# Merging the heads of a block-sparse attention layer: earlier merging, batched closing, more banks, one store a group

## The chip, the core and the metric

The kernel runs on one core of a Trainium2 chip as one program. The metric is the device time of an execution in microseconds; the profile is one execution recorded by the hardware profiler, with times in microseconds (us) from the span's start unless they are marked ns. The engines are PE (TensorE), DVE (VectorE), ACT (ScalarE), POOL (GpSimd) and SP, which here only issues transfers.

## The reference

Four sublayers run one after the other on 4096 tokens of width 256: block-sparse attention, a mixture of experts, a token mixer with an MLP, and a second mixture of experts. Each adds its input and normalises the rows. Only the end of the first sublayer and the start of the second matter here:

```python
x = _layernorm(x + _L0_attn_ref(x, ...), axis=-1)   # 16 heads of 16; blocks of 64 tokens
x = _layernorm(x + _L0_ffn_ref(x, ...), axis=-1)    # router, 8 experts (top 2), and a shared expert
```

In the attention a block of 64 queries looks at the first and last block and at its three neighbours; the first and the last block look at all tokens. The softmax's division by its sum comes after the product with the values.

## The kernel before

`attend` handles the 16 heads as eight pairs, in order. A pair takes 24 steps: 16 band steps (four blocks of queries each, i = 0 to 15) and 8 full steps (i = 16 to 23, for the first and the last block). In each step PE makes scores, ACT exponentials, and PE products with the values one step later. The maxima that the softmax subtracts are made 12 steps ahead by PE and DVE (`maximum`); PE turns them into rows (`kind == "t"`), DVE copies a row out (L806) and POOL sends it by a transfer into the query tile (`lay_row`, L916), five of them for each pair (h = 0 to 4). PE waits for row h = 4 (`row_there`, in `scores`) before step i = 16.

A result n (17 for each pair: 16 of two token tiles, the 16th of one, and a last one for the two end blocks) is copied by ACT from PSUM to `raw`, turned by PE, and copied by ACT to `context`, [128 tokens, 33 tiles, 16 heads, 17], where the 17th column is the softmax's sum (`keep`, which counts `kept`).

Only when the last pair (p = 7) has given its result n are the 16 heads of its two tiles merged: DVE inverts the sums (L816), POOL (or, for results 8 to 15, DVE, L822) multiplies by the inverses into `scaled` (L930), and POOL adds the layer's input `hidden` (L934), which SP loads into two buffers. DVE takes mean and variance (`measure`, L831, L834), ACT the root (L707), DVE the inverse and shift (L839, L841); then ACT (L713) and DVE (L847) normalise rows in place. PE turns them (`turn_rows`, L643) into two PSUM banks, and ACT and DVE copy these to `xT` (L381). SP stores each group of four tiles (512 KB), once to `rows` and once to the upper half of `part`, the residual of the next sublayer (L486). SP waits for all stores, and then all engines meet at the end of the block.

POOL's program runs in order: in the last pair the merges stand between the row transfers, `{2: range(3), 3: range(3, 4), 4: range(4, DB)}`, so results 0 to 2 follow row h = 2, result 3 follows row 3, and the others row 4.

The next block, `route`, loads weights on SP's queue (`prefetch`, 8 MB, beside 1 MB of its own), computes the router on DVE and the shared expert on PE, ACT and POOL, and stores its output `y`, two buffers of 512 KB, on SP's queue (L1231). ACT waits in `take` (L1365) until the store of two groups before has landed.

Of the kernel before, what the change touches and what calls it, by code (L numbers as in the profile page):

```python
# [13 lines left out]
P = 128  # L14
T = 4096
# [218 lines left out]
def attend(nc, qk_d, v_d, hs, ident, out_d, also_d, xT):  # L234
# [21 lines left out]
    BY_POOL = 8  # L256
    INVERSES = 4
    with ExitStack() as ctx:
# [14 lines left out]
        inv_sum = [m.sb(f"inv_sum{i}", [P, 2, H]) for i in range(INVERSES)]  # L273
        scaled = [m.sb(f"scaled{i}", [P, D]) for i in range(2)]
        hidden = [m.sb(f"hidden{i}", [P, 2, D]) for i in range(2)]
        part = [m.sb(f"part{i}", [P, 2, 6]) for i in range(2)]
# [15 lines left out]
        hidden_in = [m.sem(f"hidden_in{i}") for i in range(2)]  # L292
        ends_joined, inverted, by_pool, by_dve, added = (m.sem(a) for a in (
            "ends_joined", "inverted", "by_pool", "by_dve", "added"))
        eps_set, parted, aggregated, std_done, inv_done, shift_done = (m.sem(a) for a in (
            "eps_set", "parted", "aggregated", "std_done", "inv_done", "shift_done"))
        normed = {by: m.sem(f"normed_by_{by}") for by in ("dve", "act")}
        row_turned, row_copied, stored = m.sem("row_turned"), [m.sem(f"row_copied{i}") for i in range(2)], m.sem("stored")
# [66 lines left out]

        def before(n):

            return 2 * n if n < DB else ENDS

        def products(n, j):  # L370

            t = tiles_of(n).start + j
            return (scaled[t % 2][:, :].rearrange("p (h d) -> p h d", h=H), context[:, t, :, 0:HD],
                    inv_sum[n % INVERSES][:, j, :].rearrange("p (h a) -> p h a", a=1).broadcast_to([P, H, HD]))

        def copy_rows(eng, copy, n):

            eng.wait_ge(row_turned, n + 1)
            turned = m_ps[n % 2][:, :].rearrange("p (f t) -> p f t", f=KD)
            tiles = tiles_of(n)  # L380
            ins = copy(xT[:, :, tiles.start * P:tiles.stop * P], turned[:, :, 0:width(n) * P])  # L381
            ins.then_inc(row_copied[n % 2], 1)


        rows = context[:, :, :, :].rearrange("p n h d -> p n (h d)")[:, :, 0:D]


        INVERT_AT = [n + 4 for n in range(DB)] + [None]
        MULTIPLY_AT = {n: n + 8 for n in range(BY_POOL, DB)}
        MEASURE_AT = [12, 13, 14, 14] + [n + 11 for n in range(4, DB + 1)]  # L390
        FIRST_ROOTS = 13
        ROOTS = [(0, FIRST_ROOTS)] + [(n, n + 1) for n in range(FIRST_ROOTS, OUTS)]
        NORM_BY = {"dve": (1, 3, 5, 7, 9, 11, 13), "act": (0, 2, 4, 6, 8, 10, 12, 14, 15, 16)}
        NORMED = {n: (by, i + 1) for by, own in NORM_BY.items() for i, n in enumerate(own)}

# [20 lines left out]
        def _(sp):  # L416
# [50 lines left out]
            def load_hidden(n):  # L467
                if n >= 2:

                    sp.wait_ge(added, before(n - 1))  # L470
                to = hidden[n % 2]
                if n < DB:
                    first = BLK + 2 * n * P
                    sp.dma_start(to[:, 0:width(n), :], hs[first:first + width(n) * P, :].rearrange("(n p) d -> p n d", p=P)
                                 ).then_inc(hidden_in[n % 2], 16)
                else:
                    sp.dma_start(to[0:BLK, 0, :], hs[0:BLK, :]).then_inc(hidden_in[n % 2], 16)
                    sp.dma_start(to[BLK:P, 0, :], hs[T - BLK:T, :]).then_inc(hidden_in[n % 2], 16)
# [2246 lines left out]
```

## Time and profile before

| | us |
|---|---|
| median of 3 runs | 1901.97 (1901.92 to 1911.2) |
| the profiled execution | 1901.66 |
| its span | 1899.9 |
| PE, DVE, ACT, POOL busy | 1638.9, 1167.5, 917.8, 606.7 |

Most of the span belongs to other stages. The stage in question is the end of `attend`, from about 550 to 642 us. A row of a timeline gives start, duration, engine and line; the bracket is the idle time before it and what ended that.

### The profile page before, as it was taken

Reading aid. Unit: us, or ns where it says so; the run is one execution under the profiler, and the core shown is the slowest. Engines: PE = TensorE matmul, PEld = TensorE weight load, DVE = VectorE, ACT = ScalarE, POOL = GpSimd, SP = SyncE. Lnnn points to the kernel's source line nnn. Section 1 sums busy time; section 2 is a strip of 40 time slices with the busy share of each in tenths; the row PEclk is TensorE's granted clock in tenths of the full one; section 3 lists DMA queues with packets and bytes.
Section 4 is the critical chain, followed back from the end, with each engine's and each line's share of the span. In section 5 each row is a group of like instructions: output and inputs, shape, how many; then the busy total and the mean of one; then the engine's idle time right before and its main releaser. Section 6 shows DMA issues by size and latency. Waiting matters only on the chain. (4 is left out here: it accounts for less than half of the span.)

```text
span 1899.9 us, 35587 instructions
## 1 busy us (share of the span) xinstructions
PE 1638.9 (86%) x12958; PEld 1371.9 (72%) x12958; DVE 1167.5 (61%) x2479; ACT 917.8 (48%) x2013; POOL 606.7 (32%) x561
## 2 busy tenths in 40 slices
PE   5778999999996588799999498899993699999991
PEld 4666777777774378688888255589982599999991
DVE  4556777766776567465555388676666555555543
ACT  3305777787776463343333266554430244444433
POOL 1340000000025274577766235333320313322111
PEclk9889999999998698999999699999996699999996
DMA  5788433333302920234444531001114223333314
GB/s 184 255 176 105 82 60 65 63 67 76 92 13 77 327 74 34 54 64 73 73 69 71 123 86 45 1 1 45 45 67 155 42 68 97 94 95 82 81 16 177
DMA packets 143784, 164.90 MB, mean 87 GB/s; under 512 B 70794, under 2 KB 115968, under 8 KB 143616
## 3 DMA queue, kind: packets, MB, share of 16 engines
q1 hardware_dynamic: 107968, 111.60, 21.8%
q0 software_dynamic: 28544, 47.35, 11.7%
q10 hardware_dynamic: 7104, 3.67, 1.3%
q8 instruction: 109, 1.79, 0.4%
q14 instruction: 59, 0.48, 0.1%
HBM read 104.75 MB, written 61.08 MB: 87 GB/s over the span
## 5 line engine op out<-in xcount | busy, mean ns | idle before, releaser
L798 DVE TENSOR_REDUCE att_neg_max<-att_m_ps 128x1 f32<-128x320 f32 x496 | 216.3, 487 | 107.9 <-PE att_m_ps L518 105.5
L1897 PE MATMUL silu_h_ps<-silu_xT,silu_w_part 128*128 128x320 f32 x1536 | 236.5, 312 | 0.9 <-DVE silu_xT L1993 0.9
L1897 PEld LDWEIGHTS silu_h_ps<-silu_xT,silu_w_part 128*128 128x128 f32 x1536 | 227.0, 189 | 2.1 <-DVE silu_xT L1993 1.3
L518 PE MATMUL att_m_ps<-att_k,att_q 96*128 96x384 f32 x496 | 182.1, 381 | 10.5 <-DMA att_q<-qk 7.6
L1862 POOL DMA_INDIRECT summed<-silu_y,all_table x40 | 63.5, 1588 | 256.1 <-DVE silu_y L2033 151.1
L916 POOL DMA_DIRECT2D att_q<-att_max_row x40 | 20.1, 504 | 381.8 <-DVE att_max_row L806 379.9
L1623 POOL DMA_INDIRECT part<-layer_xT,all_table x72 | 118.6, 1648 | 60.1 <-DVE layer_xT L1744 53.4
L518 PEld LDWEIGHTS att_m_ps<-att_k,att_q 96*128 96x128 f32 x496 | 94.3, 190 | 41.3 <-issue 17.6
L1909 PE MATMUL silu_y_ps<-silu_w_part,silu_h_part 128*128 128x256 f32 x960 | 116.5, 283 | 2.2 <-DVE silu_w_part L2009 2.2
L1909 PEld LDWEIGHTS silu_y_ps<-silu_w_part,silu_h_part 128*128 128x128 f32 x960 | 115.9, 192 | 2.5 <-DVE silu_w_part L2009 2.5
L1652 PE MATMUL gelu_h_ps<-gelu_wu_part,gelu_xT 128*128 x402 | 110.1, 409 | 2.7 <-DVE gelu_wu_part L1751 2.5
L1678 PE MATMUL gelu_y_ps<-gelu_wd_high_part,gelu_hT 128*128 x512 | 108.3, 295 | 2.6 <-DVE gelu_hT L1766 2.5
L737 ACT ACTIVATE att_prob_g<-att_s_ps 128x512 f32<-128x512 f32 (+1 forms) x128 | 75.2, 587 | 56.6 <-PE att_s_ps L567 54.6
L2495 PEld LDWEIGHTS mlp_y_ps<-layer_wm_part,mlp_h_part 128*128 128x128 f32 x768 | 96.8, 194 | 7.2 <-DVE mlp_h_part L2580 5.5
L2495 PE MATMUL mlp_y_ps<-layer_wm_part,mlp_h_part 128*128 128x256 f32 x768 | 98.6, 286 | 3.8 <-DVE mlp_h_part L2580 3.8
L2550 POOL TENSOR_TENSOR mlp_h_part<-mlp_h,mlp_h_part 128x512 fp32r<-128x512 f32 x48 | 62.1, 1294 | 122.2 <-DVE mlp_h_part L2577 122.2
L2483 PE MATMUL mlp_h_ps<-mlp_n_part,layer_wf_part 128*128 128x512 f32 x384 | 95.9, 398 | 4.0 <-DVE mlp_n_part L2560 4.0
L2005 DVE TENSOR_TENSOR silu_h<-silu_gate,silu_h_ps 128x320 f32<-128x320 f32 x128 | 61.9, 484 | 60.9 <-ACT silu_gate L1954 60.6
L1954 ACT ACTIVATE silu_gate<-silu_h_ps 128x320 f32<-128x320 f32 x128 | 56.1, 438 | 80.9 <-PE silu_h_ps L1897 80.1
L727 ACT ACTIVATE att_prob_f<-att_s_ps 128x1024 f32<-128x1024 f32 x64 | 65.6, 1024 | 54.4 <-PE att_s_ps L553 54.4
L740 ACT ACTIVATE att_prob_b<-att_s_ps 128x512 f32<-128x512 f32 (+1 forms) x128 | 74.8, 584 | 34.9 <-PE att_s_ps L577 32.7
L800 DVE TENSOR_REDUCE att_chunk_max<-att_m_ps 128x1 f32<-128x512 f32 x128 | 84.7, 688 | 8.8 <-PE att_m_ps L522 7.7
(313 smaller groups left out, 4004.5 us busy)
## 6 DMA issues: line engine op xcount, KB each, us to landing
experts_w<-in_dram SPq DMA_DIRECT2D x24, 1024.0 KB, 8.0
qk<-qkv_part POOLq DMA_DIRECT2D x32, 512.0 KB, 3.6
att_k<-qk SPq DMA_DIRECT2D x192, 64.0 KB, 2.3
att_q<-qk SPq DMA_DIRECT2D x168, 64.0 KB, 3.6
v<-qkv_v POOLq DMA_DIRECT2D x8, 544.0 KB, 4.9
att_v<-v SPq DMA_DIRECT2D x8, 544.0 KB, 5.3
qkv_x<-in_dram SPq DMA_DIRECT2D x8, 512.0 KB, 6.2
rows<-att_context SPq DMA_DIRECT2D x8, 512.0 KB, 5.4
```

The source lines that it names most:

```text
L518: nc.tensor.matmul(bank[:, 0:2 * LOCAL].rearrange("p (a n) -> p a n", a=2), q[b][0:MROW, x, :], local_and_global(b, x), start=True, stop=T ...
L737: nc.scalar.activation(prob_g[x][:, 0:nb, :], s_ps[:, globals_in, 0:nb, :], ACT.Exp).then_inc(g_exp, 1)
L740: nc.scalar.activation(prob_b[x][:, :, own, :], both[:, :, own, :], ACT.Exp)
L798: ins = nc.vector.tensor_reduce(neg_max[b][:, x - 1:x], bank[:, 0:LOCAL + 2 * BLK], AX.X, ALU.max, negate=True)
L800: ins = nc.vector.tensor_reduce(chunk_max[b][:, x // 8, x % 8:x % 8 + 1], bank[:, :], AX.X, ALU.max)
L1623: nc.gpsimd.indirect_dma_start(out=sum_d, out_offset=bass.IndirectOffsetOnAxis(ap=table[:, 0, n:n + 1], axis=0), in_=y[n % YS][:, :], in_o ...
L1652: mm = nc.tensor.matmul(h_ps[s][:, :], a[:, k * P:(k + 1) * P], w[:, k, bass.ds(e, 1), :].rearrange("p e f -> p (e f)"), start=(i == 0), s ...
L1678: mm = nc.tensor.matmul(y_ps[s][:, :], a[:, k * P:(k + 1) * P], w[:, k, bass.ds(e, 1), :].rearrange("p e f -> p (e f)"), start=(i == 0), s ...
L1897: mm = nc.tensor.matmul(h_ps[u % 2][a][:, :], w12_part[f % RING][wp][:, a, k, :], xT[s][xp][:, k, rows], start=(i == 0), stop=(i == 3 * KD ...
L1909: mm = nc.tensor.matmul(y_ps[(s + j) % 2][:, :], h_part[hp][:, f, j * P:(j + 1) * P], w3_part[wp][:, f, :], start=(i == 0), stop=(i == 3 * ...
L2483: mm = nc.tensor.matmul(h_ps[f % 4][:, :], wf_part[wp][:, k, f * P:(f + 1) * P], n_part[g % 2][np_][:, k, :], start=(i == 0), stop=(i == 3 ...
L2495: mm = nc.tensor.matmul(y_ps[j % 2][:, :], h_part[g % 2][hp][:, f, j * P:(j + 1) * P], wm_part[wp][:, f, :], start=(i == 0), stop=(i == 3 ...
```

## The change

- Merging is split. The heads of pairs 0 to 6 (`front`, 7 of 8 heads in each half) are merged in place in `context` while the last pair runs: DVE inverts their sums at steps i = 0 to 8 of the last pair, POOL joins the end blocks, and for each result makes two products and then two additions over 224 columns (`merge`). POOL's order becomes results 0 and 1 after row 2, results 2 to 10 after row 3, the rest after row 4.
- The last pair's two heads are closed by DVE in nine batches of up to four tiles (`invert_last`, `scale_last`, `add_last`, `measure`, `aggregate`).
- `hidden` has three buffers. The last two heads' share of the input is loaded apart (`load_share`, six transfers with runs of 16 columns, 64 bytes) into a value tile that is free.
- There is one root for 31 tiles and one for the end tile. POOL normalises too; even groups 0, 2, 4 and 6 go to the tiles of the probabilities, which are free by then.
- Turned rows go through seven PSUM banks instead of two.
- Each group is stored once, to `rows`. The copy to `part` is made in `route` by one transfer from `rows`, issued on SP's queue behind the prefetch.

```diff
+        heads = context[:, :, :, :].rearrange("p n (a e) d -> p n a e d", a=2)
+        share = v[(LAST - 1) % 2][:, :, 0:2 * HD].rearrange("p n (a d) -> p n a d", a=2)
...
+        apart = {0: prob_b[0][:, :, :, :].rearrange("p a l t -> p (a l t)"), 2: prob_b[1][:, :, :, :].rearrange("p a l t -> p (a l t)"),
+                 4: prob_f[0][:, :, :].rearrange("p l t -> p (l t)"), 6: prob_f[1][:, :, :].rearrange("p l t -> p (l t)")}
...
+        TURN_BANKS = 7
+        COPY_BY = {"dve": (8, 10, 12, 14, 16), "act": (0, 1, 2, 3, 4, 5, 6, 7, 9, 11, 13, 15)}
+        NORM_BY = {"dve": (0, 1, 4, 5, 8, 9, 12, 13), "act": (2, 3, 10, 11), "pool": (6, 7, 14, 15, 16)}
...
@@ sync
+            def load_share():
+                sp.wait_ge(pv_done, LAST * STEPS)
+                for a in range(2):
+                    cols = slice((a * PAIRS + LAST) * HD, (a * PAIRS + LAST + 1) * HD)
+                    sp.dma_start(share[:, 0:ENDS, a, :], hs[BLK:T - BLK, cols].rearrange("(n p) d -> p n d", p=P)
+                                 ).then_inc(share_in, 16)
+                    sp.dma_start(share[0:BLK, ENDS, a, :], hs[0:BLK, cols]).then_inc(share_in, 16)
+                    sp.dma_start(share[BLK:P, ENDS, a, :], hs[T - BLK:T, cols]).then_inc(share_in, 16)
             for n in range(OUTS):
                 load_hidden(n)
+                if n == RING - 1:
+                    load_share()
             for g in range(NGRP):
...
-                for to in (out_d, also_d):
-                    sp.dma_start(scratch_rows(to, g), rows[:, GT * g:GT * (g + 1), :]).then_inc(stored, 16)
+                sp.dma_start(scratch_rows(out_d, g), finished_rows(g)).then_inc(stored, 16)
@@ tensor, turn_rows
                 if n == 0:
+                    pe.wait_ge(exp_done, TOTAL)
...
+                if n >= TURN_BANKS:
+                    by, count = COPIED[n - TURN_BANKS]
+                    pe.wait_ge(row_copied[by], count)
@@ scalar, after the last step
+            roots(0)
             out(TOTAL - 1)
             keep(PAIRS * OUTS - 1)
             normalise(2)
+            normalise(3)
+            copied(0, 1, 2)
             normalise(10)
+            copied(3, 4)
+            normalise(11)
+            roots(1)
+            copied(5, 6, 7, 9, 11, 13, 15)
@@ vector
+                i = g - LAST * STEPS
+                if 0 <= i < CLOSES:
+                    invert_front(batch(i), min(2 * i + 1, DB - 1))
+                elif i == CLOSES:
+                    invert_front(batch(CLOSES), DB)
...
+            for k in range(CLOSES):
...
+                measure(k)
...
             scale(0)
+            dve.wait_ge(pv_done, TOTAL)
+            normalise(0)
+            dve.wait_ge(kept, PAIRS * OUTS)
+            nc.vector.tensor_tensor(heads[:, ENDS, :, LAST, :], heads[:, ENDS, :, LAST, :], heads[:, ENDS + 1, :, LAST, :], ALU.add
+                                    ).then_inc(last_joined, 1)
             normalise(1)
...
+            copy_rows(dve, nc.vector.tensor_copy, "dve", 8)
             scale(1)
+            for n in (10, 12, 14, 16):
+                copy_rows(dve, nc.vector.tensor_copy, "dve", n)
@@ gpsimd
+            def merge(n):
+                pool.wait_ge(front_inverted, n // 2 + 1)
                 for j in range(width(n)):
+                    own, inverse, _ = front(n, j)
+                    nc.gpsimd.tensor_tensor(own, own, inverse, ALU.mult).then_inc(front_scaled, 1)
+                pool.wait_ge(hidden_in[n % RING], 16 * (n // RING + 1) if n < DB else 16 * (n // RING + 2))
+                for j in range(width(n)):
+                    own, _, more = front(n, j)
+                    pool.wait_ge(front_scaled, before(n) + j + 1)
+                    nc.gpsimd.tensor_tensor(own, own, more, ALU.add).then_inc(front_added, 1)
...
                 for h in range(PARTS):
                     lay_row(p, h)
                     if p == LAST and h >= 2:
-                        for n in {2: range(3), 3: range(3, 4), 4: range(4, DB)}[h]:
-                            join(n)
-            join(DB)
+                        if h == 2:
+                            join_ends()
+                        for n in {2: range(2), 3: range(2, 11), 4: range(11, OUTS)}[h]:
+                            merge(n)
+            for n in NORM_BY["pool"]:
+                normalise(n)
@@ route, sync
                 prefetch(sp)
+                shared[3](sp, residual_in)
...
+                sp.wait_ge(residual_in, 16)
@@ network
+            def residual(sp, done):
+                sp.dma_start(part[T:2 * T, :].rearrange("(p j) d -> p (j d)", p=P),
+                             rows[0].rearrange("(p j) d -> p (j d)", p=P)).then_inc(done, 16)
```

## Rows read from the trace of the kernel before

**Rows 1.** Stretches: us, then busy of each engine, PEclk, DMA share, GB/s.

```profile
600.00:612.00 12.00, 0.00 (x0) 0.00 (x0) 9.18 (x33) 0.82 (x1) 6.49 (x9) 0.51 0.31 84
...
620.00:624.00 4.00, 2.86 (x13) 2.52 (x14) 2.38 (x8) 3.31 (x8) 0.00 (x0) 0.50 1.03 345
...
628.00:632.00 4.00, 0.45 (x3) 0.05 (x2) 1.57 (x5) 1.76 (x4) 0.00 (x0) 0.50 1.04 343
```

**Rows 2.** Timeline, SP's queue: first store, first transfer of the next stage.

```profile
614.92 0.60 SPq L486 DMA_DIRECT2D rows<-att_context  x1
...
642.25 0.37 SPq L1217 DMA_DIRECT2D route_wg<-in_dram  x1
```

**Rows 3.** Timeline, PE in the last pair.

```profile
553.13 0.63 PE L599 MATMUL att_o_ps<-att_prob_b,att_v 128*17 128x128 f32 x16
...
586.99 0.74 PE L553 MATMUL att_s_ps<-att_q,att_k 97*128 97x256 f32 x4
...
598.20 0.63 PE L599 MATMUL att_o_ps<-att_prob_f,att_v 128*17 128x128 f32 x16 [0.61 <-ACT att_prob_f L727]
```

**Rows 4.** Timeline, POOL: first and last of twelve merge operations; two row transfers.

```profile
561.21 0.62 POOL L930 TENSOR_TENSOR att_scaled<-att_context,att_inv_sum 128x256 f32<-128x256 f32 x1 [6.15 <-DVE att_inv_sum L816]
...
568.99 0.73 POOL L934 TENSOR_TENSOR att_context<-att_scaled,att_hidden 128x256 f32<-128x256 f32 x1
...
572.08 0.56 POOL L916 DMA_DIRECT2D att_q<-att_max_row  x1 [2.35 <-DVE att_max_row L806]
...
577.39 0.55 POOL L916 DMA_DIRECT2D att_q<-att_max_row  x1 [1.92 <-DVE att_inv_sum L816]
```

**Rows 5.** Transfers by kind: queue, count, KB each, us to landing.

```profile
part<-route_y SPq DMA_DIRECT2D x8, 512.0 KB, 2.6
...
att_hidden<-in_dram SPq DMA_DIRECT2D x15, 256.0 KB, 2.8
...
att_q<-att_max_row POOLq DMA_DIRECT2D x8, 1.0 KB, 2.1
```

**Rows 6.** Timeline, two queues issuing query loads: start, length of all 24.

```profile
495.36 14.42 SPq L405 DMA_DIRECT2D att_q<-qk  x24
...
120.51 24.80 ACTq L405 DMA_DIRECT2D att_q<-qk  x24
```

**Rows 7.** Timeline, ACT and DVE: closing chain.

```profile
611.18 1.28 ACT L707 ACT_TABLE_LOAD   x1 [12.03 <-DVE att_mean_var L834]
...
612.83 0.32 DVE L839 RECIPROCAL att_inv<-att_std 128x26 f32<-128x26 f32 x1 [1.72 <-ACT att_std L707]
...
613.69 1.37 DVE L847 TENSOR_SCALAR att_context<-att_context,att_mean_var,att_inv 128x256 f32<-128x256 f32 x4
```

**Rows 8.** Groups, 555 to 700 us: busy us, mean ns, idle before.

```profile
L643 PE MATMUL att_m_ps<-all_ident,att_context 128*128 128x128 f32 x64 | 15.5, 420 | 23.2 <-ACT att_context L713 15.4 <-DVE layer_xT L381 7.8
...
L713 ACT ACTIVATE att_context<-att_context,att_shift,att_inv 128x256 f32<-128x256 f32 x18 | 9.7, 593 | 0.9 <-DVE att_shift L841 0.9
...
L381 ACT COPY layer_xT<-att_m_ps 128x512 f32<-128x512 f32 x7 | 4.1, 586 | 9.5 <-PE att_m_ps L643 9.5
...
L847 DVE TENSOR_SCALAR att_context<-att_context,att_mean_var,att_inv 128x256 f32<-128x256 f32 x14 | 5.4, 434 | 0.0
```

**Rows 9.** Stretches outside the stage, columns as in rows 1.

```profile
496.00:500.00 4.00, 3.87 (x44) 2.53 (x42) 2.69 (x6) 3.30 (x10) 0.49 (x1) 1.00 0.55 116
...
644.00:648.00 4.00, 4.00 (x20) 0.69 (x24) 0.67 (x7) 0.33 (x1) 0.00 (x0) 0.50 0.85 303
...
648.00:652.00 4.00, 2.80 (x24) 1.04 (x16) 1.38 (x3) 2.61 (x4) 0.75 (x1) 1.00 1.05 391
...
670.00:680.00 10.00, 9.08 (x63) 8.35 (x62) 6.99 (x12) 5.13 (x10) 6.37 (x5) 1.00 0.07 22
```

**Rows 10.** Timeline, next stage: first y store (SP), ACT copy.

```profile
679.08 11.56 SPq L1231 DMA_DIRECT2D part<-route_y  x2
...
698.13 0.37 ACT L1365 COPY route_y<-route_y_ps 128x256 f32<-128x256 f32 x1
```

More of the change, by code:

```diff
@@ L366, in before, with last_of @@
+        def last_of(tiles):
+            n = tiles.stop - tiles.start
+            return (heads[:, tiles, :, LAST, 0:HD], heads[:, tiles, :, LAST, HD:VW].broadcast_to([P, n, 2, HD]),
+                    share[:, tiles, :, :])
         def before(n):
             return 2 * n if n < DB else ENDS
[L370 to L374, printed above, removed]
@@ L391, in attend @@
[L391 to L394, printed above, removed]
+            ins = copy(xT[:, :, tiles.start * P:tiles.stop * P], turned_rows(n)[:, :, 0:width(n) * P])
+            ins.then_inc(row_copied[by], 1)
         qk = qk_d.rearrange("t h (a f) n -> t h a f n", a=2)
@@ new lines, in add_last, with measure @@
+            def add_last(k):
+                dve.wait_ge(last_scaled, k + 1)
+                if k == 0:
+                    dve.wait_ge(share_in, 96)
+                own, _, more = last_of(batch(k))
+                nc.vector.tensor_tensor(own, own, more, ALU.add).then_inc(last_added, 1)
+            def measure(k):
+                tiles = batch(k)
+                dve.wait_ge(last_added, k + 1)
+                dve.wait_ge(front_added, tiles.stop)
+                if k >= 2:
+                    dve.wait_ge(aggregated, batch(k - 2).stop)
+                for t in range(tiles.start, tiles.stop):
+                    nc.vector.bn_stats(part[k % 2][:, t - tiles.start, :], context[:, t, :, 0:HD]).then_inc(parted, 1)
@@ L851, in _, with normalise @@
+            def normalise(*results):
+                for n in results:
+                    tiles = tiles_of(n)
+                    for t in range(tiles.start, tiles.stop):
+                        ins = nc.vector.tensor_scalar(*to_rows(t), mean_var[:, t, 0:1], inv[:, t:t + 1], ALU.subtract, ALU.mult)
+                    ins.then_inc(normed["dve"], 1)
             for n in range(LEAD):
@@ new lines, in join_ends, with normalise @@
+            def join_ends():
+                pool.wait_ge(kept, LAST * OUTS)
+                for a in range(2):
+                    ends = [heads[:, ENDS + i, a, 0:LAST, :] for i in range(2)]
+                    ins = nc.gpsimd.tensor_tensor(ends[0], ends[0], ends[1], ALU.add)
+                ins.then_inc(ends_joined, 1)
+            def normalise(n):
+                pool.wait_ge(inv_done, 2 if n == DB else 1)
+                tiles = tiles_of(n)
+                for t in range(tiles.start, tiles.stop):
+                    ins = nc.gpsimd.tensor_scalar(*to_rows(t), mean_var[:, t, 0:1], inv[:, t:t + 1], ALU.subtract, ALU.mult)
+                ins.then_inc(normed["pool"], 1)
```

236 lines of the change are left out of this document (100 added, 136 removed).

## The prediction

> **What bounds the kernel now.** First I cut the end of attention into stretches [rows 1]. From 600 to 612 us PE does nothing at all and DVE and POOL work in turn: results 8 to 15 of the last pair are merged after the last pair has ended. From 616 to 636 us the transfers are the bound: their share is 1.03 to 1.04 at about 344 GB/s while PE is busy for 2.86 and 0.45 of four us. Then SP's timeline [rows 2]: sixteen stores of 512 KB, the first at 614.92, and the next stage's first transfer at 642.25. 8.39 MB at 344 GB/s are 24.4 us, so of the 27.3 us from the first store to the next stage, 24.4 are the stores and 2.9 are start, last landing and the meeting of the engines. PE's timeline [rows 3] gives the other mark: the last product with values ends at 598.83. The stretch from there to the next stage, 43.4 us, is what the change can shorten; nothing else runs meanwhile.
>
> **Stores, the gain.** Eight stores of 512 KB instead of sixteen: 4.19 MB at 344 GB/s are 12.2 us [rows 1]. With the same 2.9 us around them the stage lasts 15.1 us from its first store, 12.2 less. For the queue to stay full the groups have to be ready faster than one each 1.5 us. Three engines share the 32 tiles: DVE 16 at 0.434 us, ACT 8 at 0.593 [rows 8], POOL 8 at a price that no row shows; bounds are POOL's own 0.62 and 0.73 us for 256 columns [rows 4] and, say, twice that. Taking 0.7, POOL's tiles need 5.6 us and DVE's 7 us beside five copies of about 0.6; even at 1.4 us POOL's two groups come as third and last and the queue still has something to send. I cost it at nothing; the cover is the queue itself, and without it at 1.4 us the last group would come about 3 us late.
>
> **Turning, the second limit.** PE's 64 turns took 15.5 us [rows 8], all at a granted clock of 0.50 [rows 1]. Today they wait for two banks; with seven they can follow each other. Starting about 1 us before the first store, they end 14.5 us after it if the clock stays at 0.50, and with the last copy of 0.59 us [rows 8] that is 15.1: a tie with the stores. If the clock returns on the way, as it did within about 4 us of full work after 644 [rows 9], they end 4 to 5 us earlier. I cost it at nothing.
>
> **What comes ahead of the first store.** This is where the change gives back. Merging pairs 0 to 6 early takes POOL's work from 577 to 611 us forward, but POOL runs in order, and the transfer of row 4 is now queued behind the merges of results 2 to 10. Today row 3 is sent at 572.08 and row 4 at 577.39 [rows 4], and PE first needs row 4 for the full steps at 586.99 [rows 3]: 9.6 us of slack. Twelve operations on one tile each started 0.707 us apart (561.21 to 568.99, eleven steps) [rows 4]; a merge of two tiles is four of them, 2.83 us for 256 columns. With 224 columns it is between 7/8 of that, 2.47, and the whole, 2.83, if the fixed part dominates; the first two products no longer wait for each other's additions, so I take 2.5, near the lower end. Nine merges from 572.65 are 22.5 us: row 4 is issued at 595.2 (594.9 to 598.1), lands 2.1 us later [rows 5], and PE goes on at 597.3 instead of 586.99. PE thus waits 10.3 us (9.9 to 13.2) before the full steps, and behind it on its queue wait the values of step 15 and the turning of two results; ACT's exponentials and the results kept by ACT wait for these.
>
> After such a wait the clock is at 0.50, the lower of its two levels (1.2 of 2.4 GHz); in 600 to 612 it was 0.51 for the same reason [rows 1]. From 644 to 648 PE was busy all the time at 0.50 and from 648 the clock was 1.00 [rows 9]: four us at half speed cost 2 us. I take 2; the bounds are 0 and 12 (all eight steps at half clock). From 586.99 to 598.83 these steps took 11.8 us, so the last product now ends at 597.3 + 11.8 + 2 = 611.1 instead of 598.83, and the last exponential 0.6 us earlier, at 610.5, since the last product starts when it ends [rows 3].
>
> Meanwhile POOL's merges of results 11 to 15 (4.5 times 2.5 us) run from 595.8 to 607.1, and DVE's statistics of the last three tiles follow by 608.6. That is before ACT is free, so ACT sets the root: table load and root, 1.65 us from 611.18 to 612.83 today [rows 7], end at 612.15, and DVE's inverse and shift, 0.86 us to 613.69 today [rows 7], end at 613.0. So the first normalised tile starts at 613.0 where it was 613.69, 0.7 us earlier: some 34 us of merging were moved under the last pair, and PE's wait gives nearly all of that back. The first group now waits for two tiles on DVE in turn, ACT's copy of the last result and a small addition between them: 1.8 us, so the first store is issued at 614.8 instead of 614.92, 0.1 earlier.
>
> **Load of the share.** SP issues it when the last pair begins, after PE's values that end at 553.76 [rows 3]: about 8192 runs of 64 bytes. Queued behind it on SP's queue is `hidden` for result 3, which POOL needs at 575.1 (572.65 plus one merge). A load of `hidden` lands in 2.8 us [rows 5], so the share may take 575.1 - 553.8 - 2.8 = 18.5 us; each us more delays POOL, row 4 and PE by as much. No row shows runs of 64 bytes. The nearest are the query loads, 256 runs of 256 bytes each: 24 of them issued one after the other in 14.42 us by SP, paced by the issuing, and in 24.80 us by ACT beside other loads at the start [rows 6]. Per run that is 2.35 and 4.04 ns, so 19.2 us and 33.1 us for 8192. The first is the issue's pace, with the transfers 0.55 busy [rows 9], so 0.55 of it, 10.6 us, bounds it below. I take 14 us: no delay. At 33.1 the delay is 14.6.
>
> The Trainium skill (DMA: Bandwidth & Descriptors, section Bandwidth, the table of loads issued from GpSimd) reads a floor of about 10.5 ns per packet from its smallest load. Taken as a rate for this load, an estimate, that is 86 us, a delay of 67 us, and a kernel at 1957. The trace speaks against it as a rate: runs of 256 bytes went at 2.35 ns each [rows 6]; for runs of 64 bytes no run here shows it. I give it 0.01, out of the chance of (a) below.
>
> **Residual.** One transfer from `rows` to `part`, 4.19 MB read and written, behind the prefetch in `route`. In today's times the prefetch has landed by 670 (share 0.07 from there on) [rows 9]. At the rate above it takes 12.2 us if only one side counts and 24.4 if both do: it lands between 682 and 695. Queued behind it is the first store of `y`, issued at 679.08; its buffer is wanted again by ACT at 698.13 [rows 10]. With the store's own 2.6 us [rows 5] it lands at 685 to 698. So it is hidden, barely at the upper end. Without cover each further us counts.
>
> **Small steps.** DVE's closing of the last two heads (8 to 128 columns an operation) lies beside POOL's merges from 577 on; the inverses of the front sums stand where today's inverses stand. No cost.
>
> **Sum.** Stores -12.2, first store -0.1, the rest nothing: -12.3. The profiled execution took 1901.66 us, its span 1899.9, so 1.8 lie around it; the median of the runs shown is 0.3 higher than the execution. 1901.7 - 12.3 = 1889.4.
>
> **The rivals.** (a) The share's load is slow. For it: the shortest runs in the kernel, in a queue that runs in order. Against it: the query loads left the transfers half idle. From 18.5 us on it costs its whole excess; from 31 us on it has eaten the gain and the kernel is slower than before; at 33.1 us it is 1904, and at 41 us 1912. I give 0.15 to 18.5 to 29 us (1889 to 1900) and 0.08 to more, of which 0.05 are over 0.5% slower. (b) PE's clock stays low: through the full steps, up to 10 us more than I took, or through the turning with waits between, as today, where 64 turns of 15.5 us waited 7.8 us for copies out of the banks [rows 8]. Half of the first, 5 us, gives 1894; 7.8 us on the second, which ties with the stores, give 1897. Seven banks speak against it. Chance 0.13. (c) The residual delays `y`: at the 112 GB/s that 4.04 ns for 256 bytes would make it, 4.19 MB last 37 us, and `y` comes 12 us late: 1901. Against it: its runs are 32 KB. Chance 0.06. (d) POOL is quick enough that PE hardly waits, which takes merges of 1.2 us, half of any row; the last product at 599, merging then ends first and the kernel comes to about 1886. Chance 0.03. My forecast, with its own range of 1884.5 to 1892.4: 0.55.
>
> **How the numbers follow.** About 0.5%, 9.5 us, is what a measurement of this kernel can tell from no change; faster means below 1892.4. The forecast, (d), and the light part of (a) and (b) give 0.66; the rest of (a), (b), (c) 0.27 for no difference; 0.07 for slower, from (a) and what several small delays could add. For 8 times in 10 the range goes from 1884, which takes in POOL's and the stores' better ends, to 1900, which leaves out the heavy part of (a) and some of (c).
>
> **What would show it.** POOL's row 4 of the last pair near 595, and PE idle from 587 to about 597 with a wait on that transfer: if row 4 comes by 587 the merges were mis-sized; if it comes after 600, look whether POOL waits for `hidden`, and then the share's load was slow. The clock at 0.50 for the first full steps and 1.00 after about 4 us. The root's table load right after the last exponential, not after the statistics. Eight stores 1.5 us apart at share 1.03, and 15 us from the first store to the next stage's first transfer; if the share falls below 1 before the last store, turning or normalising is late. In `route`, the residual landed 12 to 24 us after the prefetch and ACT's copies into `y` with no wait for SP's stores. The forecast is wrong if PE's wait is much longer than 13 us, or if the next stage grows by what this one loses.

## The result, and the profile after

The kernel before took 1903.05 us (median of five runs beside the changed one), the changed kernel 1894.71: a ratio of 0.9964, 95% interval 0.9948 to 0.9979. Measured once more with the experiments it was 1897.69 against 1902.43, 0.9970 (0.9959 to 0.9981). So by the ratios the change gains 6.9 and 5.7 us, where 12.3 were forecast. Ratios are taken from fast runs alone: one run of the kernel before (1911.2 us) and one of the experiment "both" (4767 us) are left out. The time lies within the predicted range and is under the 0.5% that the prediction asked of "faster"; it had given that class 0.66 and "no difference" 0.27.

The profiled execution took 1895.61 us, its span 1893.8. To compare executions I use three marks: POOL's transfer of row 3 in the last pair, the first store, the first transfer of the next stage. The time of row 3 itself varied from 568.0 to 573.2 us over all the profiles here, and between two profiles of the changed kernel from 568.7 to 571.0, so only distances from it count. From row 3 to the first store it was 42.84 us before [rows 2, 4], from the first store to the next stage 27.33 [rows 2]. In the changed kernel SP's timeline reads:

```profile
547.65 0.37 SPq L517 DMA_DIRECT2D att_v<-in_dram  x1
...
553.81 0.60 SPq L520 DMA_DIRECT2D att_v<-in_dram  x1
554.89 0.37 SPq L506 DMA_DIRECT2D att_hidden<-in_dram  x1
...
618.05 0.34 SPq L529 DMA_DIRECT2D rows<-att_prob_b  x1
...
627.10 0.52 SPq L529 DMA_DIRECT2D rows<-att_context  x1
...
631.55 0.38 SPq L1287 DMA_DIRECT2D route_wg<-in_dram  x1
...
653.51 2.93 SPq L2734 DMA_DIRECT2D part<-rows  x1
```

The tail from the first store to the next stage is 13.50 us, 1.6 less than the 15.1 forecast. The first store, however, comes 49.32 us behind row 3 (568.73), 6.5 us later than before instead of 0.1 earlier. POOL's timeline shows row 3, the merges, and row 4 behind nine of them:

```profile
568.73 0.57 POOL L976 DMA_DIRECT2D att_q<-att_max_row  x1 [11.65 <-DVE att_max_row L843]
569.31 1.09 POOL L983 TENSOR_TENSOR att_context<-att_context 128x224 f32<-128x224 f32 x2
570.35 1.22 POOL L988 TENSOR_TENSOR att_context<-att_context,att_hidden 128x224 f32<-128x224 f32 x2
...
589.18 0.54 POOL L976 DMA_DIRECT2D att_q<-att_max_row  x1
...
598.67 0.55 POOL L983 TENSOR_TENSOR att_context<-att_context 128x224 f32<-128x224 f32 x1
599.36 0.63 POOL L988 TENSOR_TENSOR att_context<-att_context,att_hidden 128x224 f32<-128x224 f32 x1
...
616.30 10.71 POOL L1001 TENSOR_SCALAR att_context<-att_context,att_mean_var,att_inv 128x256 f32<-128x256 f32 x8 [14.96 <-DVE att_inv L892]
```

What POOL does is as predicted, only faster. PE's timeline answers to it: a wait of 8.57 us for row 4, and the last product 13.3 us after that.

```profile
592.28 1.23 PE L596 MATMUL att_s_ps<-att_q,att_k 97*128 97x256 f32 x4 [8.57 <-DMA att_q<-att_max_row]
...
605.57 0.63 PE L642 MATMUL att_o_ps<-att_prob_f,att_v 128*17 128x128 f32 x16 [0.61 <-ACT att_prob_f L778]
```

By the prediction ACT loads the root's table as soon as its last exponential is over, here at 605.42. It does so only at 614.20, and DVE's mean and variance are what it waits for [rows 7 has this wait before]:

```profile
604.40 1.02 ACT L778 ACTIVATE att_prob_f<-att_s_ps 128x1024 f32<-128x1024 f32 x1 [0.22 <-PE att_s_ps L596]
614.20 1.28 ACT L754 ACT_TABLE_LOAD   x1 [8.77 <-DVE att_mean_var L887]
```

DVE's timeline shows where the time is:

```profile
573.61 0.18 DVE L859 RECIPROCAL att_context<-att_context 128x8 f32<-128x8 f32 x1
573.82 15.89 DVE L864 TENSOR_TENSOR att_context<-att_context 128x128 f32<-128x128 f32 x1
589.74 0.72 DVE L871 TENSOR_TENSOR att_context<-att_context,att_v 128x128 f32<-128x128 f32 x1
...
590.50 1.40 DVE L881 BATCH_NORM_STATS2 att_part<-att_context 128x6 f32<-128x256 f32 x4
591.83 7.55 DVE L864 TENSOR_TENSOR att_context<-att_context 128x128 f32<-128x128 f32 x1
...
601.50 0.27 DVE L864 TENSOR_TENSOR att_context<-att_context 128x128 f32<-128x128 f32 x1
```

The multiplication that closes a batch takes 0.27 us once POOL has nothing more to merge, and 15.89 and 7.55 us beside POOL's merges. It ends both times where POOL stands a moment: the first at 589.71, in the issue of row 4 (589.18 to 589.72), the second at 599.38, right behind the gap of 0.14 us between POOL's single multiplication and the addition that waits for it (599.22 to 599.36). Between 573.74 and 589.18 POOL ran 28 two-input operations back to back. DVE's statistics and reciprocals beside them ran at their usual length (four statistics took 1.40 us, and 1.41 once POOL was through; a reciprocal 0.18). So seven of the eight batches are added only from 599.6 us on, one each 2.1 us, and the last holds the root up to 614.2.

### The profile page after: what moved, and what is told of

Same layout as the page of the kernel before. It is cut to its first block and busy times, and to the rows that moved or that the text cites. A ratio compares the mean times of both kernels' runs of the same rounds, so it can differ in the third digit from the quotient of the medians.

```text
span 1893.8 us, 35558 instructions
## 1 busy us (share of the span) xinstructions
PE 1636.6 (86%) x12958; PEld 1369.4 (72%) x12958; DVE 1184.6 (63%) x2475; ACT 913.4 (48%) x2004; POOL 619.6 (33%) x585
```

## The experiments

Each starts from the changed kernel. "Stretch" is the distance from POOL's row-3 transfer to the next stage's first transfer, in the profiled execution of each; totals are medians, the ratio against runs of the kernel before on the same chip.

| kernel | row 4 | last exponential | table load | first store | stretch | ratio of totals (95%) |
|---|---|---|---|---|---|---|
| before, two profiles | +5.3 | +26.0 | +39.1, +39.0 | +42.8 | 70.17, 69.72 | 1 |
| changed, two profiles | +20.5 | +36.7, +36.4 | +45.5 | +49.3 | 62.82, 62.83 | 0.9964, 0.9970 |
| row 4 early | +5.2 | +26.0 | +45.8 | +49.7 | 63.17 | 0.9972 (0.9961 to 0.9984) |
| other order, two profiles | +23.0 | +39.3, +42.6 | +39.3, +42.6 | +43.2, +46.4 | 56.67, 59.95 | 0.9964, 0.9958 |
| both | +5.5 | +26.0 | +36.4 | +40.2 | 53.70 | 0.9922 (0.9906 to 0.9938) |
| merges early | +5.3 | +26.0 | +34.8 | +38.6 | 52.11 | 0.9913 (0.9899 to 0.9927) |
| merges early, other order | +5.5 | +26.0 | +26.6 | +30.5 | 43.93 | 0.9873 (0.9859 to 0.9887) |
| two stores | +20.5 | +36.3 | +45.5 | +49.3 | 73.76 | 1.0031 (1.0020 to 1.0042) |
| product by tensor_scalar, no addition | +20.5 | +36.3 | +52.3 | +56.2 | 69.46 | - |
| no products or additions | +20.5 | +36.3 | +36.4 | +40.2 | 53.44 | - |

(Columns two to five: us behind row 3.)

### Row 4 early

```diff
-for n in {2: range(2), 3: range(2, 11), 4: range(11, OUTS)}[h]:
+for n in {2: range(2), 3: range(2, 4), 4: range(4, OUTS)}[h]:
```

> The changed kernel with row 4 of the last pair's maxima laid after POOL's fourth merge instead of after its eleventh; nothing else. Measure: time from the row-3 transfer to the next stage's first transfer (before 70.2 us, changed 62.8 us), and the total against the kernel before (changed: 6.9 us less).
> Theory A (VectorE's two-input operations stand still while POOL runs one two-input operation behind the other, and that sets the root): PE's idle 8.6 us ahead of row 4 goes, the last product ends near 595.5 instead of 606.2, but the closing batches still begin only when POOL's merges end, near 600, so the root stays at 612 to 614; measure 61 to 63 us, total 7 to 9 us under the kernel before.
> Theory B (PE's wait for row 4 and the slow clock behind it set the root): everything moves with the last product; measure 52 to 54 us, total 15 to 18 us under the kernel before.

PE's wait is gone, the last exponential is 10 us earlier, and nothing is gained: the stretch of 63.17 us is close to theory A's 61 to 63 and far from theory B's 52 to 54. The total of 1897.63 us is 5.3 us under the kernel before by the ratio, less than the 7 to 9 of theory A. DVE's timeline:

```profile
580.64 23.58 DVE L864 TENSOR_TENSOR att_context<-att_context 128x128 f32<-128x128 f32 x1
```

With row 4 out of the way POOL has no more gap until the single operations of its narrow results, and one multiplication is held for 23.58 us, through some 40 operations of POOL. It ends at 604.22, where POOL's first single operation is over (604.07) and the addition behind it starts (604.21). PE's wait does not set the end of the changed kernel: theory B falls as the single cause.

### The other order in a merge

```diff
-for j in range(width(n)):
-    own, inverse, _ = front(n, j)
-    nc.gpsimd.tensor_tensor(own, own, inverse, ALU.mult).then_inc(front_scaled, 1)
 pool.wait_ge(hidden_in[n % RING], 16 * (n // RING + 1) if n < DB else 16 * (n // RING + 2))
 for j in range(width(n)):
-    own, _, more = front(n, j)
+    own, inverse, more = front(n, j)
+    nc.gpsimd.tensor_tensor(own, own, inverse, ALU.mult).then_inc(front_scaled, 1)
     pool.wait_ge(front_scaled, before(n) + j + 1)
     nc.gpsimd.tensor_tensor(own, own, more, ALU.add).then_inc(front_added, 1)
```

> The changed kernel with POOL's merges in another order: tile by tile, each addition right behind its own multiplication, so that it waits for it and POOL stands a moment between the two (as in the kernel before). The same instructions, the same row order.
> Theory A: VectorE's two-input operations get through in those moments: none over 2 us (changed: 15.89 and 7.55 us). The batches close beside the merges, the last one behind the last exponential (near 607); root near 609 instead of 614; each merge 2.3 to 2.5 us instead of 2.21; measure (row-3 transfer to next stage's first transfer, changed 62.8 us) 57 to 59 us, total 10 to 13 us under the kernel before.
> Theory B: the root follows PE, whose wait for row 4 grows with the merges by 1 to 2 us; measure 63 to 65 us, total 5 to 6 us under the kernel before.

The same instructions, but each addition now waits for the multiplication just ahead of it. POOL's timeline shows the gaps, 0.07 to 0.08 us behind each multiplication:

```profile
571.42 0.58 POOL L984 TENSOR_TENSOR att_context<-att_context 128x224 f32<-128x224 f32 x1
572.08 0.63 POOL L986 TENSOR_TENSOR att_context<-att_context,att_hidden 128x224 f32<-128x224 f32 x1
572.67 0.56 POOL L984 TENSOR_TENSOR att_context<-att_context 128x224 f32<-128x224 f32 x1
```

That is enough: DVE's longest multiplication falls from 15.89 to 0.63 us,

```profile
575.93 0.63 DVE L864 TENSOR_TENSOR att_context<-att_context 128x128 f32<-128x128 f32 x1
```

and the batches keep up with the merges. The table load follows the last exponential without a pause, so the root is now set by PE, whose wait for row 4 is 11.18 us because a merge takes 2.48 us:

```profile
597.00 1.22 PE L596 MATMUL att_s_ps<-att_q,att_k 97*128 97x256 f32 x4 [11.18 <-DMA att_q<-att_max_row]
```

The stretch of 56.67 us is 6.2 shorter, just under the 57 to 59 expected, but the total, 1894.89 us, is no lower than the changed kernel's (the same ratio, 0.9964). In this profile the rest of the span, from the next stage's first transfer on, is 1266.7 us where the changed kernel has 1262.3. So I took a second profile.

> Each addition right behind its multiplication, once more. The stretch from the row-3 transfer to the next stage's first transfer was 56.7 us, but the total no lower than the changed kernel's; in its profile the routing stage ran 8 us at the clock's lower level where the changed kernel ran about 5 us there, and took 2 us longer.
> If the clock's timing follows from where the stage starts, the same again: 56 to 57 us for the stretch, a granted clock of 0.50 in the first eight us of the routing stage, 143.7 us from the routing's first transfer to the first turn of the expert stage (changed 141.3 to 141.7).
> If it is chance: 141 to 142 us.

The routing stage took 141.7 us this time, from its first transfer to the first turn of the expert stage, against 143.7 in the first profile: the reading by chance holds for it, and the rest of the span is 1262.6. But the stretch, which the other reading put at 56 to 57 us, was 59.95. What differs there is the clock behind PE's wait. In stretches, first profile, then second (columns as in rows 1):

```profile
596.00:600.00 4.00, 3.00 (x22) 2.19 (x23) 2.52 (x10) 1.14 (x2) 3.69 (x8) 0.50 0.29 82
600.00:604.00 4.00, 4.00 (x45) 2.74 (x45) 1.54 (x6) 2.51 (x5) 3.77 (x7) 0.75 0.21 61
604.00:608.00 4.00, 4.00 (x69) 2.94 (x72) 2.35 (x12) 3.19 (x4) 2.63 (x5) 1.00 0.02 5
```

```profile
596.00:600.00 4.00, 2.80 (x22) 1.98 (x22) 2.52 (x10) 1.02 (x1) 3.76 (x7) 0.50 0.33 101
600.00:604.00 4.00, 4.00 (x39) 2.90 (x41) 1.31 (x5) 2.01 (x5) 3.69 (x8) 0.50 0.16 49
604.00:608.00 4.00, 4.00 (x44) 2.62 (x40) 2.61 (x13) 1.77 (x3) 2.88 (x5) 0.50 0.07 16
608.00:612.00 4.00, 4.00 (x57) 2.68 (x49) 0.00 (x0) 2.43 (x3) 0.00 (x0) 0.69 0.00 0
```

From the first full step to the last exponential it took 13.15 and 16.54 us, against 11.06 at full clock in the kernel before (586.99 [rows 3] to 598.05). So the same wait costs 2.1 or 5.5 us of clock on top of itself, and once DVE is out of the way the root pays it. Which part of the totals it makes up is not shown by two profiles.

### Both

> Both edits: row 4 laid after POOL's fourth merge, and each addition right behind its multiplication.
> Theory A: PE ends near 596 and the batches close beside POOL's merges, which end near 604 and now set the last batch: root near 607; measure (changed 62.8 us) 55 to 57 us, total 12 to 15 us under the kernel before.
> Theory B: the same as row 4 early alone, 52 to 55 us.
> If row 4 alone and the order alone each give nothing and both together do, the two waits are parallel and either one holds the root.

Each edit alone moves the total by nothing or little; together they give 15 us against the kernel before, 8 to 9 more than the changed kernel (ratio 0.9922 against 0.9964 and 0.9970, each against the kernel before on its own chip). The stretch is 53.70 us, a little under the 55 to 57 expected. Two waits ran side by side, PE's for row 4 and DVE's for POOL, and each alone was long enough to hold the root: as the last sentence of the expectation has it. What is late now is POOL, whose last merge for the first root ends at 606.19, and DVE's last statistics start 0.1 us behind it:

```profile
604.92 0.58 POOL L984 TENSOR_TENSOR att_context<-att_context 128x224 f32<-128x224 f32 x1
605.57 0.62 POOL L986 TENSOR_TENSOR att_context<-att_context,att_hidden 128x224 f32<-128x224 f32 x1
```

### Merges early

POOL stood 11.65 us ahead of row 3 (its row above). Seven merges instead of two go there, two behind it; the order inside a merge is the changed kernel's.

```diff
-for n in {2: range(2), 3: range(2, 11), 4: range(11, OUTS)}[h]:
+for n in {2: range(7), 3: range(7, 9), 4: range(9, OUTS)}[h]:
```

> The changed kernel's own order inside a merge (two multiplications, two additions), but seven merges ahead of row 3, where POOL stood 11.65 us, two behind it, and eight behind row 4.
> Theory A: PE waits no more, POOL's merges end 5 x 2.21 = 11 us earlier, near 590; VectorE is held from row 4's gap until then (12 to 15 us) and closes its batches from 589 on at 2.1 us each, the last near 604; root near 605, measure (row-3 transfer to next stage's first transfer, changed 62.8 us, row 4 early 63.2 us) 53 to 55 us, total 14 to 18 us under the kernel before.
> If instead the batches only wait for their merges, and nothing holds VectorE, the root follows the last exponential near 597: measure 46 to 48 us.

Stretch 52.11 us, a little under the 53 to 55 expected, total 1885.68. DVE is still held, from behind row 4's gap to the first gap among POOL's narrow results (592.5), and the batches follow one another after that:

```profile
579.97 12.52 DVE L864 TENSOR_TENSOR att_context<-att_context 128x128 f32<-128x128 f32 x1
```

PE is as early as in "row 4 early", yet that gave nothing and this gives 11 us of stretch. The difference between them is when POOL's stream ends.

### Merges early, in the other order

```diff
-for n in {2: range(2), 3: range(2, 11), 4: range(11, OUTS)}[h]:
+for n in {2: range(6), 3: range(6, 8), 4: range(8, OUTS)}[h]:
```

and the order of the second experiment.

> Six merges ahead of row 3, two behind it, the rest behind row 4, and each addition right behind its multiplication: both waits taken away, and POOL's merges brought forward into its idle time.
> Theory A: PE ends near 596, POOL's merges near 595, the batches close beside them; root at 598 to 600, first store near 603, measure (changed 62.8 us, both edits 53.7 us) 45 to 48 us, total 20 to 25 us under the kernel before.
> Rival: the tail behind the root then costs more, because PE comes out of a longer stretch without work at its lower clock and POOL's normalising (1.34 us a tile) still holds two stores: 49 to 51 us.

Stretch 43.93 us, a little under the 45 to 48 expected, total 1878.29 us, 24 us under the kernel before: faster than both kernels. No multiplication of DVE takes over 0.63 us, PE does not wait for row 4, and ACT's table load comes 0.63 us after the last exponential:

```profile
597.03 1.28 ACT L754 ACT_TABLE_LOAD   x1 [0.63 <-DVE att_mean_var L887]
```

The rival (a longer tail) did not come: 13.48 us from the first store to the next stage, as in the changed kernel.

### Which of DVE's operations are held

The product by tensor_scalar, one tensor and a scalar for each partition, and no addition:

```diff
-nc.vector.tensor_tensor(own, own, inverse, ALU.mult).then_inc(last_scaled, 1)
+for t in range(batch(k).start, batch(k).stop):
+    for a in range(2):
+        own = heads[:, t, a, LAST, 0:HD]
+        ins = nc.vector.tensor_scalar(own, own, heads[:, t, a, LAST, HD:VW], None, ALU.mult)
+ins.then_inc(last_scaled, 1)
...
-nc.vector.tensor_tensor(own, own, more, ALU.add).then_inc(last_added, 1)
```

> The changed kernel with POOL and the row order as they are, but VectorE closing the last two heads with operations of one tensor each: the product with the sums' inverses by tensor_scalar, head by head and tile by tile (eight operations of 128x16 a batch in place of one of 128x128), and the addition of the hidden columns of these two heads left out. The output and the routing behind it are then other numbers, so only the stretch counts, not the total.
> Theory A: nothing of VectorE stands still beside POOL's merges; the batches close as the merges come, the last behind the last exponential (near 606); root near 609, measure (row-3 transfer to next stage's first transfer, changed 62.8 us) 56 to 58 us.
> Theory C (any VectorE operation on these strided tiles waits for POOL, whatever its inputs): some of the small operations take over 5 us, root at 613 to 616, measure 62 to 65 us.

My theory in that form fell: the small tensor_scalar stood just as long, the first one 15.78 us where others of its kind take 0.2.

```profile
575.14 0.18 DVE L859 RECIPROCAL att_context<-att_context 128x8 f32<-128x8 f32 x1
575.37 15.78 DVE L866 TENSOR_SCALAR att_context<-att_context 128x16 f32<-128x16 f32 x1
```

The other seven of the first batch took 11.12 us from 591.06 on, where 0.22 each would be 1.5. The stretch of 69.46 us is longer than either theory had it: the first batch closes at 602, and with eight small operations each of the later ones takes 2.75 us instead of 2.1.

So it is not two tensors alone that make an operation wait. Theory C says that all of DVE's operations on these tiles do; the next run asks for that by leaving the products and additions out (in the routines `scale_last` and `add_last`).

> The changed kernel with POOL and the row order as they are, but without VectorE's products and additions for the last two heads: the batches consist of the reciprocal, the statistics and their aggregation alone. Left out are the scaling of the heads 7 and 15 and the addition of their hidden columns, so the routing gets other numbers and only the stretch counts. The tensor_scalar form of the product had stood still beside POOL as the tensor_tensor form had, which the theory of the two inputs did not expect; this asks whether those closing operations, in either form, are all that stands.
> Theory A (the closing products hold VectorE's queue, nothing else there waits for POOL): no instruction of VectorE over 2 us; the batches keep up with POOL's merges, which end near 603; the table load follows the last exponential (36.4 us behind row 3) at once; root some 7.6 us earlier, measure (row-3 transfer to next stage's first transfer, changed 62.8 us both times) 55 to 57 us.
> Theory C (every operation of VectorE on these tiles waits for POOL): the statistics or the reciprocals now stand for 7 to 16 us, measure 61 to 65 us.

Nothing is held: reciprocals, statistics and their aggregation run at their usual length beside POOL, the batches keep up, and the table load follows the last exponential.

```profile
594.52 1.41 DVE L876 BATCH_NORM_STATS2 att_part<-att_context 128x6 f32<-128x256 f32 x4 [2.97 <-issue]
596.03 0.38 DVE L882 BATCH_NORM_AGGREGATE att_mean_var<-att_part 128x2 f32<-128x6 f32 x4
599.94 0.19 DVE L859 RECIPROCAL att_context<-att_context 128x6 f32<-128x6 f32 x1 [3.53 <-ACT att_context L737]
...
607.54 1.28 ACT L754 ACT_TABLE_LOAD   x1
```

The stretch is 53.44 us, 9.4 less; 55 to 57 was expected because I had taken the gain of the root as 7.6 us where the table load moved by 9.1 (from 45.5 to 36.4 us behind row 3). Theory C falls, and the stall of the closing products and additions alone is worth 9.4 us here, with PE's wait still in place. Products and additions were left out together, so what the additions add to it is not shown.

The Trainium skill (SBUF — State Buffer, section Who interferes with whom) says that VectorE and GpSimd share a second pair of ports to SBUF under an exclusive lock, that a VectorE operation with two SBUF inputs takes it, that a `tensor_scalar` can take it too, and that one with a single input outside such modes does not. The three kernels agree: the tensor_tensor product was held 15.89 us, the tensor_scalar product 15.78, the statistics not at all. It also says that whoever comes first has the pair for the whole instruction while the other is fully blocked; here the block lasted over 28 instructions of POOL and not one, and ended only where POOL stood, and the measurement decides. That the ports are the cause is the page's account; the runs show which operations are held, beside what, and for how long.

### The stores

```diff
-sp.dma_start(scratch_rows(out_d, g), finished_rows(g)).then_inc(stored, 16)
+for to in (out_d, also_d):
+    sp.dma_start(scratch_rows(to, g), finished_rows(g)).then_inc(stored, 16)
```

and the copy in the routing stage left out.

> The changed kernel with the part of the stores undone: each group of finished rows is stored twice at the end of the attention, and the copy of them in the routing stage is gone. Everything else as changed.
> By the term of the stores (-12.2 us): from the first store to the next stage's first transfer 24 to 27 us instead of 13.5, measure 74 to 76 us instead of 62.8, total 4 to 6 us above the kernel before.
> If the copy in the routing stage costs something after all (0.6 us by the offsets of the later stages), the total rises that much less than the stretch of the stores.
> Rival: normalising, and not the stores, set the pace of the tail in the changed kernel; then the second store costs less, 5 to 8 us.

From the first store to the next stage 24.43 us instead of 13.50, at a share of 1.01 to 1.04 from 620 to 640, total 5.9 us above the kernel before:

```profile
620.00:624.00 4.00, 3.75 (x34) 3.49 (x33) 3.74 (x11) 4.00 (x10) 4.00 (x4) 1.00 1.02 355
...
636.00:640.00 4.00, 0.00 (x0) 0.00 (x0) 0.00 (x0) 0.00 (x0) 0.00 (x0) 0.50 1.01 362
```

The halved stores are worth 10.9 us of stretch, and by the ratios 0.61% of 1902, 11.6 us of total. Without that part the change loses. The routing stage is not shorter without the copy (143.6 us from its first transfer to the first turn of the expert stage, against 141.3 and 141.8 in the two profiles of the changed kernel), so no cost of the residual shows. The rival, normalising as the bound, falls for two stores.

### The changed kernel and the kernel before once more

> The changed kernel once more, beside the others on one chip. Two readings of why its profile reached row 3 at 568.7 us and the profiles of row 4 early, of the other order and of both at 573.2, 570.8 and 571.4, though nothing ahead of that row differs in them: one execution differs from another (then this one lies anywhere from 568 to 573), or the build does (then 568 to 569 again). From the row-3 transfer to the next stage's first transfer 62 to 64 us by either; total 5 to 9 us under the kernel before.

Row 3 came at 570.96 us and the stretch was 62.83: the time of row 3 differs from one execution of this kernel to another, and its stretch does not.

> The kernel before, unchanged, for a second profile. In the profiles of the changed kernel and of six kernels derived from it, the stages behind the routing take 2 to 6 us longer than in the one profile of the kernel before (from the first product of the last dense stage to that of the next 274.2 to 275.1 us against 273.0).
> Reading 1 (one execution differs from another): this profile lies among those of the changed kernel, 274 to 275 us.
> Reading 2 (the change lengthens the later stages, which it doesn't touch): again 273.0.

From the first product of the last dense stage to that of the next 273.1 us, as in the first profile, where the changed kernel has 274.7 and 274.9: reading 2, by two profiles of each. From the next stage's first transfer to the end of the span the two profiles of before have 1257.7 and 1258.8 us, those of the changed kernel 1262.3 both. About 4 us are given back there, almost all in stages that the change doesn't touch. One part can be named, POOL's idle time ahead of the second routing; POOL's timelines of the kernel before (second profile) and of the changed kernel:

```profile
1434.88 0.23 POOL L1386 IOTA route_counts_i<- 128x128 int32 x1 [23.12 <-POOLq L2445]
```

```profile
1427.10 0.23 POOL L1458 IOTA route_counts_i<- 128x128 int32 x1 [23.99 <-POOLq L2517]
```

0.87 us more; 23.99 again in the changed kernel's second profile. In the last expert stage the granted clock is 0.99 on the mean where it was 1.00, over 354 us (before, second profile, and changed):

```profile
1504.20:1857.00 352.80, 350.56 (x2565) 349.25 (x2566) 198.99 (x456) 159.08 (x417) 92.59 (x68) 1.00 0.29 74
```

```profile
1497.60:1851.80 354.20, 351.08 (x2565) 349.76 (x2566) 198.93 (x456) 159.10 (x417) 92.93 (x68) 0.99 0.28 73
```

The stage is 1.4 us longer here, and 2.3 in the second profile of the changed kernel. Why POOL's idle time is longer and the clock lower was not tried and stays open.

## Why the prediction was half right

**Stores: right.** Tail 13.50 us instead of 15.1 and of 27.33 before. The gain of 13.8 is over the 12.2 of the term, since less stands around the transfers: 4.19 MB at the 344 GB/s of [rows 1] are 12.2, and the store queue moved up to 368 GB/s:

```profile
616.00:620.00 4.00, 3.27 (x14) 2.87 (x15) 3.96 (x15) 3.24 (x7) 3.69 (x3) 0.50 0.28 109
620.00:624.00 4.00, 4.00 (x34) 3.98 (x33) 3.84 (x12) 3.94 (x9) 4.00 (x4) 0.85 0.91 334
624.00:628.00 4.00, 2.75 (x22) 2.02 (x20) 2.57 (x6) 2.95 (x7) 3.02 (x3) 1.00 1.03 368
```

**Turning: no cost, as taken.** The clock was 0.85 and 1.00 in the two stretches that hold most of it, so turning was not the tie with the stores; PE was through before 628.

**POOL's normalising: mis-sized, harmless.** 10.71 us for 8 tiles, 1.34 us each, where 0.7 was taken; it is the 1.4 of the bound. POOL's last tile is over at 627.01 and the last store is issued at 627.10, so this store waits for POOL; but the share stands at 1.03 from 624 to 628, so the queue was still fed.

**Row 4 and PE's wait: right in mechanism.** Row 4 20.45 us behind row 3 instead of 23.1, because a merge of two tiles is 2.21 us and not 2.5; PE idle 8.57 us instead of 10.3; the clock behind it cost 2.1 us (13.14 us from the first full step to the last exponential against 11.06), where 2 was taken.

**Share and residual: hidden, as taken.** SP issued the six pieces of the share in 6.8 us (547.65 to 554.41), and the last landed 2.3 to 3.4 us after its issue at 553.81: 8.5 to 9.6 us for the whole load where 14 were taken and 10.6 was the lower bound. So rival (a) did not come. The residual was issued at 653.51 and took 21.2 us, which lies between the 12.2 and 24.4 of the prediction, and the routing stage did not grow by it. (Rival (c) has a slip: 4.04 ns for 256 bytes make 63 GB/s and not 112; the transfer ran at 198.)

**Small steps: wrong, and with them the root.** "DVE's closing of the last two heads ... lies beside POOL's merges ... No cost" is the step that failed: the hold costs 9.4 us where nothing was taken. It put two engines' work side by side because the engines are two, and did not ask whether these operations can run at one time. The products were held 15.89 and 7.55 us, and so the sentence that ACT is free later than DVE, and sets the root, turned round: DVE was 8.8 us later than ACT. The rows to see it by were in the trace of before, though not among those I chose: one operation of DVE on 256 columns took 1.86 us in the first routing, beside POOL's subtraction, and 0.42 in the second, where POOL had nothing to do (kernel before, timelines of DVE, then POOL):

```profile
657.05 1.86 DVE L1463 TENSOR_TENSOR route_hit<-route_value,route_top 128x256 f32<-128x256 f32 x1
...
1447.99 0.42 DVE L1463 TENSOR_TENSOR route_hit<-route_value,route_top 128x256 f32<-128x256 f32 x1
```

```profile
656.06 5.12 POOL L1392 TENSOR_TENSOR route_x_part<-layer_xT,route_x_part 128x1024 fp32r<-128x1024 f32 x2
```

And the kernel before multiplied and added in turn, each waiting for the other, which kept POOL's stream open; the change took those waits away, and I counted that as a gain for POOL only. Without the stall the stretch is 53.4 us, 4.4 less than the 57.8 that the prediction's terms make (42.7 from row 3 to the first store and 15.1), as POOL's merges and the stores were both quicker than taken. So it is partly luck that the forecast came out near the time: a missed cost of 9.4 us stood against 4.4 us by which other terms were too dear, and the stretch came out only 5 us longer than forecast.

**The sum: a term was missing.** It ended at the next stage. The 4 us that the later stages gave back were in none of its terms and none of its rivals. In the profiles, two of each kernel, the mean stretch falls from 69.9 to 62.8, by 7.1, and less 4.1 this is 3.0. Another 1.5 us lie ahead of row 3, where two executions of one kernel differ by more (568.7 and 571.0). Where the rest of the measured 5.7 to 6.9 us lies the profiles don't show.

## What to carry to other kernels

Before two engines' work is put side by side, look in the trace for the same kinds of operation already running beside each other, and compare their length with that of the same operation alone: an instruction that is 1.86 us beside another engine's and 0.42 without is a warning of a stall, not of a slow instruction. A stream of back-to-back operations on one engine can keep another engine's operation out for as long as it lasts (here up to 23.6 us), and a wait inside the stream that looks like waste may be what lets the other through. Where two waits run side by side, removing one shows nothing: test each alone and both together before either is called harmless.

## What the runs showed that was not expected

- A held DVE multiplication came through in gaps of 0.07 to 0.08 us of POOL's stream, while it stood through 28 of the merges' operations that follow each other without a wait in the changed kernel, and through some 40 in "row 4 early". The holds of 15.9, 7.6 and 23.6 us each ended at a gap or at the issue of a row.
- A pause of 11 us on PE cost 2.1 us of clock in one execution and 5.5 us in another of the same kernel: full speed returned some 5 us after the restart in the one (granted 0.75 in 600 to 604), some 13 us after it in the other (0.50 up to 610, 1.00 from 611).
- Loads of 248 KB in runs of 64 bytes landed 4.6 us after their issue (median of two), and all 8192 runs were in within 9.6 us: under the 10.6 to 33.1 us that the query loads had bounded.
- POOL needed 1.34 us for a tensor_scalar over 256 columns, more than the 0.62 to 0.73 of its two-tensor operations over as many [rows 4].
